# In the first head pair of an adaLN block, the next pair's projection starts in slot 1 with 8 matmuls a slot, and two modulation loads go ahead of the swap of Q

## The chip, the cores and the metric

The kernel runs as one program on all 8 cores of a Trainium2 chip. Cores 0 to 3 are one die, cores 4 to 7 the other. Each core works on half of the token tiles of one of the 4 batch entries, and the cores exchange nothing. The metric is the device time of the slowest core in microseconds; lower is better. Each core has a TensorE (PE) for matmuls, a VectorE (DVE), a ScalarE (ACT), a GpSimd (POOL), and a SyncE (SP) that here issues all transfers; every engine works its own queue strictly in order and waits on semaphores.

## What is computed

The reference, cut to what matters: attention and a feed-forward layer with top-2 LoRA experts, both behind a layer norm that is scaled, shifted and gated by a modulation computed from a condition vector.

```
mod = (silu(c) @ wmod).reshape(4, 6, 1, -1)
sa, ca, ga, sb, cb, gb = (mod[:, 0], ..., mod[:, 5])
h = layernorm(x) * (1 + ca) + sa
q, k, v = split_heads(h @ Wq.T), split_heads(h @ Wk.T), split_heads(h @ Wv.T)
attn = softmax(where(causal, q @ k.T, -inf) / sqrt(64))
x = x + ga * ((attn @ v) @ Wo.T + bo)
h = layernorm(x) * (1 + cb) + sb
x = x + gb * (h @ W.T + b + lora_top2(h))
```

x is 4 x 1024 x 1024, with 16 heads of width 64. Matmuls run on operands split into a high and a low part (X_hi, X_lo), so each product is three matmuls: hi times hi, hi times lo, lo times hi.

## The kernel before

The attention phase starts with a stretch of some 74 us in which x is loaded and normalized, transposed, and the first pair's projections are made. After it the 16 heads are worked as 8 pairs (loop n over PAIRS). A pair has 8 units (2 heads by 4 query tiles); unit u has 2, 4, 6 or 8 key tiles of 128. The units are pipelined over 11 slots j. In slot j:

- PE makes the scores of unit j (`scores`, L526), the transposes of the probabilities of unit j-2 (`transposes`, L554), in slots 1 and 3 the transposes of V, in even slots from 4 on the context of a finished pair of units (`context`, L569), and last a part of the next pair's projection (`project`, L588);
- DVE takes the row maximum of unit j (L1000), the normalization of unit j-1 (L1010), the low half of the transposed probabilities of unit j-2 (L1018), then pieces of other work: the low half of V (L1046), the low half of a projected Q or K (`qk_lo`, L1036 and L1039), and in slots 0, 2, 4 and 6 one step of the sum for the late modulation vectors (`late_sum`, L1060 and L1062);
- ACT makes the high halves of the transposed probabilities, the exponentials of unit j (L809), the high half of V (L865), the copy of a finished projection out of its bank (`copy_z`, L845), the high half of Q or K (L856), and the high halves of later projection weights (`later_w_hi`, L895);
- POOL makes the low halves of projection weights, W_lo (L499), one by one.

A projection unit is 24 matmuls of 512 columns into the one bank psX: Q (unit 0), two halves of K (units 1, 2) and two halves of V (units 3, 4). They fill what PE would otherwise wait. Which of them stands in which slot is written by hand in the table `PLAN` (L81): unit: (first slot, matmuls in each slot). `parts_of` (L152) reads it. In the first pair (n = 0) only the Q and K of pair 1 come from the table, since the first pair's own Q, K and half of V are made before slot 0. There, slot 0 holds the other half of V: 20 of its 24 matmuls stand ahead of the scores of unit 0 (FIRST_COVER), 4 behind them. Slots 1 and 2 of the first pair hold no projection.

Before scores of unit 0, Q must be swapped between partition halves by two transfers (`swap_q`, L409), which wait for the low half of Q. In SP's queue the first two late modulation loads (`load_late`, L400, into the two halves of late_w) stand behind this swap. `late_sum` of slot 0 needs the first of them, of slot 2 the second. Late_w also serves, before that, as the place of the first V weights (half 1) and of two of the sums of the early modulation (half 0); PE has read the last of these when `early_cols` stands at 3.

Of the kernel before, what the change touches and what calls it, by code (L numbers as in the profile page):

```python
# [72 lines left out]
QUNIT, V0 = 0, 3  # L73
QK = 3
ZMM = KT * 3
# [3 lines left out]
FIRST_UNITS = 4  # L79

PLAN = {3: (0, (24,)), 4: (1, (12, 12)), 0: (3, (12, 12)), 1: (5, (12, 12)), 2: (7, (8, 8, 8))}  # L81
assert all(sum(counts) == ZMM for _, counts in PLAN.values())

LATE_SLOTS = (0, 2, 4, 6)

# [32 lines left out]
MOD_GROUPS = ((0, 1, 2, 3), (4, 5), (6, 7))  # L118
# [17 lines left out]
def qk_place_of(pair, unit):  # L136

    return [u for u in order_of(pair) if u < QK].index(unit)
# [7 lines left out]
def planned(n, unit):  # L146

    pair = n if unit >= V0 else n + 1
    return None if pair == PAIRS or (pair == 0 and unit < FIRST_UNITS) else pair


def parts_of(n, slot):  # L152

    if n == PAIRS - 2 and slot in LAST_NEXT:
        unit, count = LAST_NEXT[slot]
        done = sum(c for t, (u, c) in LAST_NEXT.items() if u == unit and t < slot)
        return [(n + 1, unit, done, done + count)]
    if n == PAIRS - 1:
        done = sum(c for t, c in LAST_OWN.items() if t < slot)
        return [(n, V0, done, done + LAST_OWN[slot])] if slot in LAST_OWN else []  # L160
    if n == 0 and slot < 3:
        return [(n, V0 + 1, 0, ZMM)] if slot == 0 else []
    if n == PAIRS - 2 and slot > 2:
        return []
    return [(planned(n, unit), unit, sum(counts[:slot - first]), sum(counts[:slot - first + 1]))
            for unit, (first, counts) in PLAN.items()
            if 0 <= slot - first < len(counts) and planned(n, unit) is not None]


def ending(n, slot):  # L170

    for pair, unit, _, end in parts_of(n, slot):
        if end == ZMM:
            return pair, unit
    return None


def z_count(pair, unit):

    return val(pair, ZUNITS, order_of(pair).index(unit) + 1) if pair else FIRST_Z[unit]  # L180


def zs_count(pair, unit):

    return pair * ZUNITS + order_of(pair).index(unit) + 1 - QK


def val(n, per, count):

    return n * per + count  # L190
# [26 lines left out]
def attention_phase(nc, x, c, wearly, wlate, wqkv, wo, w, lb, bo, other_limit, mod_cols, identf, ones, ctxT, Wo, wo_at,  # L217
# [5 lines left out]
    with ExitStack() as ctx:  # L223
# [3 lines left out]
        def sem(name):  # L227
            return ctx.enter_context(nc.semaphore(name))
# [59 lines left out]
        def psum(name, shape):  # L288
# [19 lines left out]
        early_sum, early_cols, mod_ready, first_v_loaded = (  # L308
            sem("early_sum"), sem("early_cols"), sem("mod_ready"), sem("first_v_loaded"))
# [6 lines left out]
        z_done, zs_done, qkhi_done, qklo_done, qx_done = (  # L316
            sem("z_done"), sem("zs_done"), sem("qkhi_done"), sem("qklo_done"), sem("qx_done"))
# [18 lines left out]
        def late_slice(n, slot):  # L336

            return n * len(LATE_SLOTS) + LATE_SLOTS.index(slot)
# [46 lines left out]
        @block.sync  # L385
        def _(sp):
            def load_w(pair, part):
                n = 3 * pair + part
                if pair:

                    sp.wait_ge(w_ready, max(n - 1, 3))
                sp.dma_start(W_in[:, n % 2, :, :], wqkv[pair, part, :, :, :]).then_inc(w_in[n % 2], 16)

            def load_early(i):
                if i >= EARLY_RING:

                    sp.wait_ge(early_sum, i - EARLY_RING + 1)
                sp.dma_start(early_w[i % EARLY_RING][:, :], wearly[i, :, :]).then_inc(early_loaded[i % EARLY_RING], 16)

            def load_late(n, slot):  # L400
                i = late_slice(n, slot)
                if i >= 2:

                    sp.wait_ge(late_acc, i - 1)
                v, k = i // KT, i % KT
                sp.dma_start(late_w[:, i % 2, :], wlate[k * P:(k + 1) * P, (LATE[v] - GA) * E:(LATE[v] - GA + 1) * E]
                             ).then_inc(late_in[i % 2], 16)

            def swap_q(pair):  # L409

                par = pair % 2

                sp.wait_ge(qklo_done, val(pair, 2 * QK, 2 * qk_place_of(pair, QUNIT) + 2))
                sp.dma_start(Qx[par][0:D, :, :].bitcast(F32), Qs[par][D:P, :, :].bitcast(F32)).then_inc(qx_done, 16)
                sp.dma_start(Qx[par][D:P, :, :].bitcast(F32), Qs[par][0:D, :, :].bitcast(F32)).then_inc(qx_done, 16)

            sp.dma_start(c_in[:, :], c).then_inc(c_loaded, 16)
            sp.dma_start(limit[:, :], other_limit).then_inc(limit_loaded, 16)

            def load_x(half):  # L420
                for t in range(half * OWN, (half + 1) * OWN):
                    sp.dma_start(xn[:, t, :], x[t * P:(t + 1) * P, :]).then_inc(x_loaded[t], 16)

            load_x(OWN_HALF)
            load_w(0, 0)
            for i in GROUP_PIECES[0]:
                load_early(i)
            load_w(0, 1)
            sp.dma_start(first_v_in, wqkv[0, 2, :, :, :]).then_inc(first_v_loaded, 16)
            load_x(OTHER_HALF)  # L430
            for group in (1, 2):
                for i in GROUP_PIECES[group]:
                    load_early(i)
            load_w(1, 0)
            load_w(1, 1)
            swap_q(0)

            load_late(0, LATE_SLOTS[0])
            load_late(0, LATE_SLOTS[1])
            def load_wo(k):  # L440
                sp.dma_start(Wo_in[:, k:k + 2, :], wo[:, k:k + 2, :]).then_inc(wo_in[k // 2], 16)

            def load_tile(t):
                sp.dma_start(xt[t][:, :], x[t * P:(t + 1) * P, :]).then_inc(x_in[t], 16)

            for n in range(PAIRS - 1):
                load_w(n + 1, 2)
                if n + 2 < PAIRS:
                    load_w(n + 2, 0)
                load_late(n, LATE_SLOTS[2])  # L450
                if n + 2 < PAIRS:
                    load_w(n + 2, 1)
                load_late(n, LATE_SLOTS[3])
                if n == PAIRS - 3:

                    sp.wait_ge(gates_ready, ROWS)
                    sp.dma_start(bo_b[:, :], bo.broadcast_to([P, E])).then_inc(bo_in, 16)
                    sp.dma_start(LB_in[:, :], lb).then_inc(lb_in, 16)
                if n == PAIRS - 2:

                    sp.wait_ge(z_done, z_count(n + 1, V0 + 1))
                    for k in range(0, KT, 2):
                        load_wo(k)
                swap_q(n + 1)
                load_late(n + 1, LATE_SLOTS[0])
                load_late(n + 1, LATE_SLOTS[1])

            sp.wait_ge(z_done, z_count(PAIRS - 1, 1))
            load_tile(0)
            load_late(PAIRS - 1, LATE_SLOTS[2])  # L470

            sp.wait_ge(z_done, z_count(PAIRS - 1, V0))
            load_tile(1)

            sp.wait_ge(w_ready, 3 * PAIRS)
            sp.wait_ge(scores_done, val(PAIRS - 1, UNITS, 0))
            for i in range(WW_AHEAD):
                sp.dma_start(Ww_in[:, 2 * i:2 * i + 2, :], w[:, 2 * i:2 * i + 2, :]).then_inc(ww_in[i], 16)
            load_late(PAIRS - 1, LATE_SLOTS[3])
# [40 lines left out]
        def _(pe):  # L520
            def projection_operands(unit, k, product):
                which, half = UNIT_OF[unit]
                a, b = ((0, 0), (0, 1), (1, 0))[product]
                return W[a][:, which, k, :], hT[b][half][:, k, :]
# [62 lines left out]

            def project(pair, unit, lo, hi):  # L588
                if lo == 0:
                    if pair:  # L590

                        pe.wait_ge(zs_done, zs_count(pair, unit) - 1)
                    else:

                        pe.wait_ge(lnaff_done, len(FIRST_STEPS))
                    pe.wait_ge(w_ready, val(pair, 3, UNIT_OF[unit][0] + 1))
                for i in range(lo, hi):
                    weight, moving = projection_operands(unit, i // 3, i % 3)
                    out = psZ[:, :] if pair else first_bank[unit]
                    last = pe.matmul(out, weight, moving, start=i == 0, stop=i == ZMM - 1)  # L600
                if hi == ZMM:
                    last.then_inc(z_done, 1)
# [159 lines left out]
            for n in range(PAIRS):  # L762
                for j in range(SLOTS):
                    parts = parts_of(n, j)
                    if j == 0:

                        pair, unit, lo, hi = parts[0]
# [21 lines left out]
                    for part in parts:  # L789
                        project(*part)  # L790
# [1002 lines left out]
```

## Time and profile before

| | us |
|---|---|
| time, median of 3 runs | 569.27 (568.96 to 569.47) |
| the profiled execution, its own time | 569.05 |
| span of its slowest core (core 1) | 566.2 |
| spans of the other cores | 562.2 to 565.4 |
| mean granted TensorE clock of core 1 | 0.962 |
| first pair on core 1, from its scores of unit 0 to those of pair 1 | 79.12 to 124.98 |

Busy shares of the span on core 1: PE 89%, DVE 73%, ACT 48%, POOL 22%. A timeline row gives start and duration; a duration of a matmul overlaps the next one's by some tenths of a us, so that what one costs is read from the distance of the starts: 12 matmuls of 512 columns take 2.80 us at full clock. In square brackets stands how long the engine had been idle, and what released it. The granted clock is given as a share of 2.4 GHz: 1.00 is 2.4 GHz, 0.50 is 1.2 GHz.

### The profile page before, as it was taken

How to read it: one execution, taken by the hardware profiler on the slowest of the kernel's cores; microseconds unless marked ns; L12 is line 12 of the kernel's file. 1: busy time of each engine (PE TensorE's matmuls, PEld its weight loads, DVE VectorE, ACT ScalarE, POOL GpSimd, SP SyncE). 2: the span in 40 equal slices, each digit the busy share in tenths (PEclk: the TensorE clock that was granted, in tenths of full speed). 3: DMA queues.
4: the chain of work that ended last, by engine and by line, in shares of the span. 5: the costliest groups of instructions: out<-in, count | busy, mean ns of one | idle time of the engine just before them, and what ended most of it. 6: DMA issues, size and time to landing. Idle time of an engine off the chain costs nothing. (4 is left out here: it accounts for less than half of the span.)

```text
span 566.2 us, 7404 instructions; the slowest of 8 cores (562.2 to 566.2 us)
## 1 busy us (share of the span) xinstructions
PE 501.2 (89%) x2680; PEld 421.7 (74%) x2680; DVE 411.0 (73%) x719; ACT 272.9 (48%) x507; POOL 126.7 (22%) x65
## 2 busy tenths in 40 slices
PE   0577889999999999999999999999868999489995
PEld 0465667888887878887887888888746888389995
DVE  4999547756865985885787696586979839966654
ACT  1556655655564644664464556354294335213220
POOL 1034631111200301111111030110059506221110
PEclk9979897999999999999999999999977999979999
DMA  7995054602724352363171273118682009000011
GB/s 203 334 341 199 1 159 107 164 19 74 164 60 75 97 126 76 67 157 59 27 181 35 74 193 106 40 35 248 198 234 47 0 2 278 1 0 39 1 42 69
DMA packets 16291, 61.33 MB, mean 108 GB/s; under 512 B 2304, under 2 KB 2688, under 8 KB 15232
## 3 DMA queue, kind: packets, MB, share of 16 engines
q1 hardware_dynamic: 16256, 60.87, 39.0%
q8 instruction: 21, 0.34, 0.2%
q14 instruction: 14, 0.11, 0.1%
HBM read 54.57 MB, written 2.10 MB: 100 GB/s over the span
## 5 line engine op out<-in xcount | busy, mean ns | idle before, releaser
L600 PE MATMUL psX<-hT_hi,W_hi 128*128 128x512 f32 x280 | 114.9, 410 | 0.0
L600 PE MATMUL psX<-hT_lo,W_hi 128*128 128x512 f32 x280 | 110.6, 395 | 0.0
L600 PE MATMUL psX<-hT_hi,W_lo 128*128 128x512 f32 x280 | 110.6, 395 | 0.0
L499 POOL TENSOR_TENSOR W_lo<-W_in,W_hi 128x1024 fp32r<-128x1024 f32 x21 | 50.1, 2386 | 252.7 <-ACT W_hi L895 252.7
L821 ACT ACTIVATE PT_hi<-psT 128x512 fp32r<-128x512 f32 (+1 forms) x96 | 47.1, 525 | 61.4 <-PE psT L565 61.1
L600 PEld LDWEIGHTS psX<-hT_hi,W_lo 128*128 128x128 f32 x280 | 53.0, 189 | 11.5
L600 PEld LDWEIGHTS psX<-hT_lo,W_hi 128*128 128x128 f32 x280 | 53.3, 190 | 9.1
L600 PEld LDWEIGHTS psX<-hT_hi,W_hi 128*128 128x128 f32 x280 | 53.4, 191 | 9.0
L1010 DVE TENSOR_SCALAR Pb<-Pb,rinv 128x256 f32<-128x256 f32 (+1 forms) x64 | 58.2, 909 | 0.3
L1018 DVE TENSOR_TENSOR PT_lo<-psT,PT_hi 128x512 fp32r<-128x512 f32 (+1 forms) x96 | 54.2, 591 | 4.2 <-ACT PT_hi L821 4.0
L565 PE MATMUL psT<-identf,Pb 128*128 128x128 f32 x320 | 48.2, 281 | 6.9 <-DVE Pb L1010 4.3
L584 PE MATMUL psPV<-PT_hi,Vs 128*128 128x256 f32 x192 | 47.8, 286 | 1.7 <-DVE PT_lo L1018 1.7
L845 ACT ACTIVATE Zs<-psX 128x512 f32<-128x512 f32 x34 | 20.4, 599 | 56.9 <-PE psX L600 56.9
L1000 DVE TENSOR_REDUCE negmax<-psB 128x1 f32<-128x512 f32 (+1 forms) x32 | 30.4, 950 | 23.3 <-PE psB L550 23.2
L565 PEld LDWEIGHTS psT<-identf,Pb 128*128 128x128 f32 x320 | 37.1, 143 | 13.4 <-DVE Pb L1010 9.3
L585 PE MATMUL psPV<-PT_lo,Vs 128*128 128x256 f32 x192 | 45.2, 283 | 0.0
L1000 DVE TENSOR_REDUCE negmax<-psA 128x1 f32<-128x256 f32 (+1 forms) x32 | 22.1, 690 | 31.8 <-PE psA L550 31.3
L584 PEld LDWEIGHTS psPV<-PT_hi,Vs 128*128 128x128 f32 x192 | 37.1, 193 | 3.6 <-DVE PT_lo L1018 3.3
L1062 DVE SCALAR_TENSOR_TENSOR mod_acc<-late_w,c_silu,mod_acc 128x1024 f32<-128x1024 f32 x28 | 38.8, 1385 | 0.1
L585 PEld LDWEIGHTS psPV<-PT_lo,Vs 128*128 128x128 f32 x192 | 37.2, 194 | 0.0
L809 ACT ACTIVATE Pb<-psB,negmax 128x512 f32<-128x512 f32 (+1 forms) x32 | 29.0, 905 | 14.8 <-DVE negmax L1000 14.8
L809 ACT ACTIVATE Pb<-psA,negmax 128x256 f32<-128x256 f32 (+1 forms) x32 | 22.1, 691 | 24.9 <-DVE negmax L1000 24.9
(268 smaller groups left out, 1047.6 us busy)
## 6 DMA issues: line engine op xcount, KB each, us to landing
late_w<-in_wlate SPq DMA_DIRECT2D x32, 512.0 KB, 6.6
W_in<-in_wqkv SPq DMA_DIRECT2D x23, 512.0 KB, 5.2
early_w<-in_wearly SPq DMA_DIRECT2D x16, 512.0 KB, 18.7
Ww_in<-in_w SPq DMA_DIRECT2D x4, 1160.0 KB, 10.6
xn<-in_x SPq DMA_DIRECT2D x8, 512.0 KB, 14.1
Qx<-Qs SPq DMA_DIRECT2D x16, 256.0 KB, 3.7
Wo_in<-in_wo SPq DMA_DIRECT2D x4, 1024.0 KB, 11.0
xt<-in_x SPq DMA_DIRECT2D x4, 512.0 KB, 10.7
```

Source lines behind the costliest of these rows:

```text
L499: pool.tensor_tensor(out=W[1][:, part, :, :], in0=W_in[:, n % 2, :, :], in1=W[0][:, part, :, :].bitcast(F32), op=ALU.subtract).then_inc(w_ ...
L565: last = pe.transpose(psT[i % 2][:, t * P:(t + 1) * P], Pb[:, u % 2, (k0 + t) * P:(k0 + t + 1) * P], identf[:, :])
L584: pe.matmul(psPV[:, q], v, hi[:, k, q], start=k == 0, stop=False)
L585: last = pe.matmul(psPV[:, q], v, lo[:, k, q], start=False, stop=k == tiles - 1)
L600: last = pe.matmul(out, weight, moving, start=i == 0, stop=i == ZMM - 1)
L809: act.activation(Pb[:, u % 2, 0:width], psS[u % 2][:, 0:width], ACT.Exp, bias=negmax[:, u:u + 1], accum_out=rowsum[:, u:u + 1]).then_inc(e ...
L821: act.activation(hi[:, k0:k0 + nk, q:q + P], psT[i % 2][:, 0:nk * P].rearrange("p (k q) -> p k q", q=P), ACT.Copy).then_inc(pthi_done, 1)
L845: act.activation(z_copy(pair, unit)[:, :], psZ[:, :] if pair else first_bank[unit], ACT.Copy).then_inc(zs_done, 1)
L1000: dve.tensor_reduce(negmax[:, u:u + 1], psS[u % 2][:, 0:key_tiles(u) * P], AX.X, ALU.max, negate=True).then_inc(max_done, 1)
L1010: dve.tensor_scalar(Pb[:, u % 2, 0:width], Pb[:, u % 2, 0:width], rinv[:, u:u + 1], None, ALU.mult).then_inc(norm_done, 1)
L1018: dve.tensor_tensor(lo[:, k0:k0 + nk, q:q + P], psT[i % 2][:, 0:nk * P].rearrange("p (k q) -> p k q", q=P), hi[:, k0:k0 + nk, q:q + P].bit ...
L1062: ins = dve.scalar_tensor_tensor(out=acc[:, :], in0=late_w[:, i % 2, :], scalar=c_silu[:, k:k + 1], in1=acc[:, :], op0=ALU.mult, op1=ALU.add)
```

## The change

A second table gives the first pair a plan of its own: Q of pair 1 in slots 1 to 3 and the first half of K in slots 4 to 6, 8 matmuls in each slot (before: Q in slots 3 and 4, K in slots 5 and 6, 12 in each). The other half of K stays in slots 7 to 9. Slot 1 of the first pair now begins a projection into psX, so `project` waits there for the low half of the first pair's own Q, which is read out of the same bank. On SP, the late load of slot 2 goes right behind the two weight loads ahead of it, then SP waits for `early_cols` at 3 and issues the late load of slot 0, and the swap of Q comes behind both. No instruction is added or taken away on any engine but the wait on SP.

```
+FIRST_PLAN = {0: (1, (8, 8, 8)), 1: (4, (8, 8, 8)), 2: (7, (8, 8, 8))}
...
-    if n == 0 and slot < 3:
-        return [(n, V0 + 1, 0, ZMM)] if slot == 0 else []
+    if n == 0 and slot == 0:
+        return [(n, V0 + 1, 0, ZMM)]
...
-            for unit, (first, counts) in PLAN.items()
+            for unit, (first, counts) in (PLAN if n else FIRST_PLAN).items()
...
             load_w(1, 0)
             load_w(1, 1)
+            load_late(0, LATE_SLOTS[1])
+
+            sp.wait_ge(early_cols, len(MOD_GROUPS))
+            load_late(0, LATE_SLOTS[0])
             swap_q(0)
-
-            load_late(0, LATE_SLOTS[0])
-            load_late(0, LATE_SLOTS[1])
...
-                    if pair:
+                    if (pair, unit) == (1, QUNIT):
+
+                        pe.wait_ge(qklo_done, 2)
+                    elif pair:
```

PE, slots 1 and 2 of the first pair, before: the transposes of V (L619), the scores of unit 2 into psA, the transposes of unit 0 (which wait for DVE's normalization, norm_done), and the scores of unit 3.

```order
L619 MATMUL psPV<-identf,Zs 128x128 [waits zs_done]
L619 MATMUL psPV<-identf,Zs 128x128 x3
L547 MATMUL psA<-Ks_81,Qs_79 128x512 [waits exp_done,zs_done]
L548 MATMUL psA<-Ks_81,Qx_80 128x512
L547 MATMUL psA<-Ks_81,Qs_79 128x256
L548 MATMUL psA<-Ks_81,Qx_80 128x256
L550 MATMUL psA<-mask,ident 128x256
L565 MATMUL psT<-identf,Pb 128x128 [waits norm_done]
L565 MATMUL psT<-identf,Pb 128x128
L547 MATMUL psB<-Ks_81,Qs_79 128x512 [waits exp_done]
```

The same place after: 8 projection matmuls (5 are left out here) stand between the transposes of V and the scores of unit 2, and 8 more follow the transposes of unit 0.

```order
L624 MATMUL psPV<-identf,Zs 128x128 [waits zs_done]
L624 MATMUL psPV<-identf,Zs 128x128 x3
L605 MATMUL psX<-hT_hi_74,W_hi 128x512 [waits w_ready,qklo_done]
L605 MATMUL psX<-hT_lo_76,W_hi 128x512
L605 MATMUL psX<-hT_hi_74,W_lo 128x512
...
L549 MATMUL psA<-Ks_81,Qs_79 128x512 [waits exp_done,zs_done]
L550 MATMUL psA<-Ks_81,Qx_80 128x512
L549 MATMUL psA<-Ks_81,Qs_79 128x256
L550 MATMUL psA<-Ks_81,Qx_80 128x256
L552 MATMUL psA<-mask,ident 128x256
L567 MATMUL psT<-identf,Pb 128x128 [waits norm_done]
L567 MATMUL psT<-identf,Pb 128x128
```

The first two waits of the projection, for the weights (w_ready) and the low half of Q (qklo_done), have moved from slot 3 to slot 1.

SP, from the weight loads of pair 1 on, before:

```order
L392 DMA W_in<-in_wqkv 128x1024 [waits w_ready] x2
L414 DMA Qx_80<-Qs_79 64x1024 [waits qklo_done]
L415 DMA Qx_80<-Qs_79 64x1024
L406 DMA late_w<-in_wlate 128x1024 x2
L392 DMA W_in<-in_wqkv 128x1024 [waits w_ready] x2
```

And after:

```order
L393 DMA W_in<-in_wqkv 128x1024 [waits w_ready] x2
L407 DMA late_w<-in_wlate 128x1024
L407 DMA late_w<-in_wlate 128x1024 [waits early_cols]
L415 DMA Qx_80<-Qs_79 64x1024 [waits qklo_done]
L416 DMA Qx_80<-Qs_79 64x1024
L393 DMA W_in<-in_wqkv 128x1024 [waits w_ready] x2
```

The two late loads no longer wait behind the swap's wait for the low half of Q; the swap stands behind a wait for early_cols.

ACT, slots 3 and 4 of the first pair, before: the high half of V, the high half of pair 1's V weights, the transposed probabilities of unit 2, the exponential of unit 4, and the copy of Q.

```order
L865 ACTIVATE Vs<-psPV 128x8x64 [waits vt_done]
L895 ACTIVATE W_hi<-W_in 128x1024 [waits z_done,w_in1]
L821 ACTIVATE PT_hi_88<-psT 128x4x128 [waits tp_done]
L821 ACTIVATE PT_hi_88<-psT 128x2x128 [waits tp_done]
L809 ACTIVATE Pb,rowsum<-psA,negmax 128x256 [waits tp_done,max_done]
L845 ACTIVATE Zs<-psX 128x512 [waits vt_done,z_done]
```

And after:

```order
L870 ACTIVATE Vs<-psPV 128x8x64 [waits vt_done]
L850 ACTIVATE Zs<-psX 128x512 [waits vt_done,z_done]
L900 ACTIVATE W_hi<-W_in 128x1024 [waits z_done,w_in1]
L826 ACTIVATE PT_hi_88<-psT 128x4x128 [waits tp_done]
L826 ACTIVATE PT_hi_88<-psT 128x2x128 [waits tp_done]
L814 ACTIVATE Pb,rowsum<-psA,negmax 128x256 [waits tp_done,max_done]
L861 ACTIVATE Qs_82<-Zs 64x512 [waits zs_done]
```

The copy of Q moves from slot 4 to slot 3, and its high half from slot 5 to slot 4; on DVE its low half (L1036 before) moves with it from slot 5 to slot 4, ahead of that slot's late sum. The copy of the first half of K stays in slot 6.

## Rows read from the trace of the kernel before

**Rows 1.** Page and cores: busy; spans, clock; transfers, KB, us to landing.

```profile
PE 501.2 (89%) x2680; PEld 421.7 (74%) x2680; DVE 411.0 (73%) x719; ACT 272.9 (48%) x507; POOL 126.7 (22%) x65
...
core 1: 566.2 us, clock 0.962
core 2: 565.4 us, clock 0.962
...
late_w<-in_wlate SPq DMA_DIRECT2D x32, 512.0 KB, 6.6
```

**Rows 2.** Timeline of PE, core 1, first pair: start, duration, [idle <-releaser].

```profile
79.12 0.36 PE L547 MATMUL psA<-Ks,Qs 128*128 128x256 f32 x1 [0.25 <-issue]
...
81.44 0.48 PE L547 MATMUL psA<-Ks,Qs 128*128 128x512 f32 x1
...
84.91 0.44 PE L565 MATMUL psT<-identf,Pb 128*128 128x128 f32 x2 [2.41 <-DVE Pb L1010]
...
88.00 1.12 PE L565 MATMUL psT<-identf,Pb 128*128 128x128 f32 x4 [1.21 <-DVE Pb L1010]
...
94.30 0.28 PE L547 MATMUL psA<-Ks,Qs 128*128 128x256 f32 x1
...
106.03 0.44 PE L600 MATMUL psX<-hT_hi,W_hi 128*128 128x512 f32 x1
...
108.83 0.39 PE L547 MATMUL psB<-Ks,Qs 128*128 128x512 f32 x1
...
124.98 0.28 PE L547 MATMUL psA<-Ks,Qs 128*128 128x256 f32 x1
```

**Rows 3.** Windows, core 1: length, busy PE PEld DVE ACT POOL, PEclk, DMA, GB/s.

```profile
82.50:88.90 6.40, 2.67 (x12) 1.88 (x12) 4.65 (x10) 3.02 (x7) 0.19 (x1) 0.83 0.99 250
88.90:93.60 4.70, 4.70 (x14) 3.84 (x14) 3.65 (x7) 3.24 (x5) 0.12 (x1) 0.50 0.17 39
93.60:108.80 15.20, 15.20 (x91) 13.21 (x90) 12.18 (x19) 7.63 (x16) 4.64 (x2) 1.00 0.50 127
```

**Rows 4.** Timeline of DVE, core 1, first pair.

```profile
83.18 0.75 DVE L1060 TENSOR_SCALAR mod_acc<-late_w,c_silu 128x1024 f32<-128x1024 f32 x1 [3.00 <-DMA late_w<-in_wlate]
...
83.92 0.67 DVE L1000 TENSOR_REDUCE negmax<-psB 128x1 f32<-128x512 f32 x1
...
87.46 0.48 DVE L1010 TENSOR_SCALAR Pb<-Pb,rinv 128x512 f32<-128x512 f32 x1
...
89.45 1.21 DVE L1000 TENSOR_REDUCE negmax<-psB 128x1 f32<-128x1024 f32 x1
...
92.42 0.69 DVE L1046 TENSOR_TENSOR Vs<-psPV,Vs 128x512 fp32r<-128x512 f32 x1 [0.64 <-ACT Vs L865]
...
102.50 1.40 DVE L1036 SCALAR_TENSOR_TENSOR Qs<-Zs,Qs 64x512 fp32r<-64x512 f32 x2 [0.27 <-ACT Qs L856]
...
105.05 1.97 DVE L1010 TENSOR_SCALAR Pb<-Pb,rinv 128x512 f32<-128x512 f32 x1
...
107.27 1.27 DVE L1062 SCALAR_TENSOR_TENSOR mod_acc<-late_w,c_silu,mod_acc 128x1024 f32<-128x1024 f32 x1
```

**Rows 5.** Timeline of POOL and of SP's queue, core 1.

```profile
77.97 4.72 POOL L499 TENSOR_TENSOR W_lo<-W_in,W_hi 128x1024 fp32r<-128x1024 f32 x2 [6.32 <-ACT W_hi L895]
...
104.35 2.39 POOL L499 TENSOR_TENSOR W_lo<-W_in,W_hi 128x1024 fp32r<-128x1024 f32 x1 [8.49 <-ACT W_hi L895]
...
75.81 1.62 SPq L406 DMA_DIRECT2D late_w<-in_wlate  x2
```

**Rows 6.** Timelines of core 3, POOL and DVE: a late sum beside weight splits.

```profile
77.84 4.74 POOL L499 TENSOR_TENSOR W_lo<-W_in,W_hi 128x1024 fp32r<-128x1024 f32 x2 [6.44 <-ACT W_hi L895]
...
81.69 1.43 DVE L1060 TENSOR_SCALAR mod_acc<-late_w,c_silu 128x1024 f32<-128x1024 f32 x1 [1.64 <-DMA late_w<-in_wlate]
```

**Rows 7.** Timeline of PE, core 2: scores of unit 0, first pair and pair 1.

```profile
79.80 0.35 PE L547 MATMUL psA<-Ks,Qs 128*128 128x256 f32 x1
...
124.67 0.28 PE L547 MATMUL psA<-Ks,Qs 128*128 128x256 f32 x1
```

More of the change, by code:

```diff
@@ L81 @@
 PLAN = {3: (0, (24,)), 4: (1, (12, 12)), 0: (3, (12, 12)), 1: (5, (12, 12)), 2: (7, (8, 8, 8))}
-assert all(sum(counts) == ZMM for _, counts in PLAN.values())
+FIRST_PLAN = {0: (1, (8, 8, 8)), 1: (4, (8, 8, 8)), 2: (7, (8, 8, 8))}
+assert all(sum(counts) == ZMM for _, counts in (*PLAN.values(), *FIRST_PLAN.values()))
 LATE_SLOTS = (0, 2, 4, 6)
```

## The prediction, made before the changed kernel was run

> **What bounds the kernel now.** I read the page first: PE is busy 89% of the span, no other engine over 73% [rows 1], so what an edit is worth is what it takes from PE's idle or slow time on the slowest core. Then the cores: core 1 ends last with 566.2 us, core 2 with 565.4 [rows 1]. The edit touches the first pair alone, so I read PE's timeline there [rows 2]. The reader is to see two gaps ahead of the transposes of units 0 and 1, 2.41 and 1.21 us, both released by DVE's normalization. DVE's timeline says why the first is so long: DVE stood 3.00 us waiting for the first late load before it could do the late sum of slot 0 (83.18), and the row maximum of unit 1 came only at 83.92, though its scores were there at 81.3 [rows 4]. That load was issued at 75.81, behind the swap [rows 5]. Last the windows: from 82.5 to 88.9 PE is busy 2.67 of 6.40 us, and behind that the granted clock is 0.50, that is 1.2 GHz, from 88.9 to 93.6 [rows 3]. So slots 1 to 3 lose three ways: a late load, nothing to fill the gaps, and 4.7 us of matmuls at half clock. From slot 4 (94.30) to slot 7 (108.83) PE is never idle, with 12 fill matmuls a slot.
>
> **The late loads.** The first can now be issued when PE has read the early sums, some 9 us ahead of the swap, and the second about 40 us ahead of its use. Both are landed when DVE wants them; the 3.00 us wait goes. What is late next is the port between DVE and POOL. A normalization of 128x512 takes 0.48 us alone (87.46) and took 1.97 at 105.05, while POOL ran a W_lo from 104.35 to 106.74: it ended 0.28 us behind it [rows 4, 5]. Core 3 shows it for this very late sum: its load was there at 81.69, yet the sum took 1.43 instead of 0.75 us, until 83.12, with POOL's two W_lo ending at 82.58 [rows 6]. So these steps of DVE stand still while a W_lo runs. On core 1 the sum becomes ready at 80.15, just as the first of the two W_lo ends (77.97 plus half of 4.72 is 80.3 [rows 5]). I take it that it gets in between the two: 80.2 to 80.9. The second W_lo then runs to about 83.2, the row maximum of unit 1 (which reads PSUM) at 81.3, and the normalization of unit 0 waits for the port until 83.1 and ends at 83.4 (before: 84.85). The other order is a rival below.
>
> The swap moves behind a wait that is over before its own, so it costs nothing; it may land sooner for having no 1 MB issued behind it, at most the 0.25 us that PE waited at 79.12 [rows 2]. I take 0.
>
> **Slots 0 to 3, PE's own work.** Eight fill matmuls cost 1.87 us (12 take 2.80, from 106.03 to 108.83 [rows 2]). From the scores of unit 0 to those of unit 2: 2.32 (79.12 to 81.44). Then fill 1.87, scores of unit 2 0.90 (two matmuls of 512 columns, three of 256, and the change over), transposes of unit 0 0.18, fill 1.87, scores of unit 3 1.10 (four of 512 columns, one of 256, and the change over), transposes of unit 1 0.36, transposes of V 0.36, fill 1.87: 10.83 us, so slot 4 begins at 89.95. Does it wait in between? It reaches the transposes of unit 0 at 84.2, DVE is through at 83.4: 0.8 us to spare. It reaches those of unit 1 at 87.3; DVE's row maximum of unit 2 follows the scores at 84.3 and its normalization ends at 85.8. No wait. Before, the same stretch took 94.30 - 79.12 = 15.18. **Gain 4.35 us**, and 12 more matmuls are not yet counted. The first fill also needs Q's weights of pair 1: their W_lo is ready at 80.3, PE comes at 81.44. The second W_lo, 83.2, is needed in slot 4. With PE busy through slots 1 to 3, I expect the clock to stay at 2.4 GHz; the sum above already has it so.
>
> **Slots 4 to 6.** 24 fill matmuls stand here instead of 36: 12 x 0.2275 = 2.73 less, 11.80 instead of 14.53 us. But here DVE turns into the bound. First, the context of slot 4 needs the low half of V, whose chain from the scores of unit 3 (row maximum, exponential, both halves of V) took 89.45 to 93.11, 3.66 us [rows 4]. Unit 3's scores end at 87.5, so V is there at 91.2 and PE at 90.8: 0.4. From there DVE has, in order: the reciprocal 0.1, row maximum 0.35, normalization of unit 3 0.75, a wait of 0.3 for ACT, two low halves 1.0, the low half of Q 1.40 (L1036 [rows 4], new in this slot) behind its own 0.4 for ACT, the late sum 1.2 [rows 4], then of slot 5 0.1, 0.6, 0.35, 0.3 and 0.6: 7.5 us, to 98.7. PE wants the last of these (its transposes of unit 4 reuse that bank) at 98.2 and one more 0.37 later: 0.5 + 0.3. W_lo of pair 1's V now starts near 92 and can hold the low half of Q, by anything from 0 (no row shows this step beside a W_lo) to the 1.2 us left of it. I take 0.4, since the nearest rows are steps that were held [rows 4, 6]. Waits in all 0.4 + 0.8 + 0.4 = 1.6, bounds 0 and 2.0. **Gain 2.73 - 1.6 = 1.1 us**. By the Trainium skill (SBUF — State Buffer, section "SBUF: two separate sides"), the pair of ports that VectorE and GpSimd share is an exclusive lock, taken also by a VectorE step with two SBUF inputs, as the low half of Q is, against a GpSimd step that reads SBUF; by that alone the hold would be the full 1.2 and the time 0.3 to 0.5 us more than below. From slot 7 on nothing differs: the second half of K stands as before, and no load is late (the last one of the pair is issued near 95, takes 6.6 us [rows 1] and is summed near 103).
>
> **The sum.** 4.35 + 1.1 = 5.5 us on core 1: its first pair falls from 45.86 (79.12 to 124.98 [rows 2]) to 40.4. A cross check: pair 1 has the same work and 26 fill matmuls more, and even a first pair with no idle and full clock would save only some 7. Core 2 lost less before: 44.87 us [rows 7]. It began 0.7 later and would now end last: 79.80 + 40.4 + (565.4 - 124.67) = 560.9. So the span falls from 566.2 to 560.9. The profiled time is 569.05, 2.85 above its span, and 0.22 under the median 569.27: 560.9 + 2.85 + 0.22 = **564.0 us**. All later waits are relative to work before them, so the rest moves along.
>
> **Rivals.** (a) Port order: POOL's second W_lo gets in ahead of the late sum, which then ends at 83.1, as on core 3 [rows 6]. Row maximum of unit 1 at 83.2 instead of 81.3; the fills hide 0.5 of that, the rest arrives at the low half of V and slot 4: 1.4 us more, 565.4. For it: two W_lo stand back to back, and the margin is 0.1 us. (b) The clock falls all the same. PE rests little, but the stage ahead has gaps too. At 0.50, 4.70 us of work cost 2.35 too many [rows 3]: 566.3. (c) DVE's steps overlap better than I add them, no wait in slots 4 to 6: 562.4. For it: DVE was idle part of these slots before. (d) The fill does not fill: the W_lo for Q's weights comes late on PE's queue at slot 1, with the scores of unit 2 queued behind it. It has 1.1 us to spare; each us beyond costs one: 566 and more. Against: POOL had been idle 6.32 us before it [rows 5]. (e) Slower than before: the short waits in slots 4 to 6, now that each slot has a third less fill, bring the clock to 1.2 GHz there and keep it. Each us of busy PE at half clock costs 0.5, so it decides from 11 us of the first pair on; the pair before had about 7, between 82.5 and 93.6 [rows 3]. Three stretches as the one seen (7 us lost) give 570.8. The Trainium skill (TensorE: Matmul & The Clock Gate, section "A second HAM failure mode: psum-queue depth-cycling") tells of a kernel whose frequent short idles did this. Against: the stretch from 93.6 to 108.8 stayed at 1.00 [rows 3], and 1.6 us of waits in 14 is little.
>
> **How the numbers follow.** Forecast 0.50 (563.4 to 564.6); (a) 0.14; (b) 0.13; (c) 0.12; (d) 0.04; (a), (b) and (d) together, near no change, 0.04; (e) 0.03. The range goes from (c) to (b), with up to half a us more for the holds that no row prices: 562.2 to 566.8; it leaves out some 0.11; cut below (b), it would leave out 0.24. Over 0.2% faster (under 568.1; about what can be told from no change): 0.93; within 0.2%: 0.04; slower: 0.03.
>
> **What would show it.** DVE's late sum of slot 0 at 80.2 with no wait for a DMA; PE's gaps of 2.41 and 1.21 gone; slot 4 near 90, slot 7 near 103.5; granted clock 1.00 through slots 1 to 3; new short waits of PE for DVE in slots 4 and 6; the first pair 40 to 41 us on every core, so that cores differ less. Wrong if the pair stays over 43 us, or if a later pair grows.

## The result and the profile after

| | before | after |
|---|---|---|
| time, median of 5 runs each, us | 569.27 | 564.53 |
| ratio of the two, with its 95% interval | | 0.9916 (0.9897 to 0.9935) |
| the profiled execution, its own time | 569.05 | 564.11 |
| span of its slowest core | 566.2 (core 1) | 562.2 (core 4) |
| spans of the other cores | 562.2 to 565.4 | 558.5 to 561.7 |

The change makes the kernel 4.7 us faster; the forecast was 564.0 with a range of 562.2 to 566.8. (In some executions of every kernel here one die or both show a lower clock and the time is longer; the medians above count one such execution, of 611.59 us after the change, while the ratios, times, spans and lengths below leave such executions or cores out, as cores 6 and 7 in the trace of experiment 2, but for four of the nine executions of experiment 6, where one die is near a clock of 0.95.)

The page and the cores of after, against [rows 1]: PE and DVE are as busy as before, and the slowest core is another one, core 4.

```profile
PE 499.8 (89%) x2680; PEld 421.0 (75%) x2680; DVE 412.4 (73%) x719; ACT 272.5 (48%) x507; POOL 127.3 (23%) x65
...
late_w<-in_wlate SPq DMA_DIRECT2D x32, 512.0 KB, 5.4
...
core 4: 562.2 us, clock 0.965
```

The work is the same, so the shares of the page hardly move. The time to landing, 5.4 us here and 6.6 in [rows 1], is a median over all 32 late loads of another core; in the kernel before it lies between 5.0 and 6.8 from core to core, so nothing is read from it. What moved is in the first pair. PE's timeline of after, core 4, first pair (start, duration, then the idle time ahead with its releaser), against [rows 2]:

```profile
80.50 0.35 PE L549 MATMUL psA<-Ks,Qs 128*128 128x256 f32 x1
...
85.55 0.38 PE L567 MATMUL psT<-identf,Pb 128*128 128x128 f32 x2
...
91.35 0.28 PE L549 MATMUL psA<-Ks,Qs 128*128 128x256 f32 x1
...
92.67 0.36 PE L586 MATMUL psPV<-PT_hi,Vs 128*128 128x256 f32 x1
...
98.78 0.39 PE L549 MATMUL psA<-Ks,Qs 128*128 128x512 f32 x1
...
100.40 0.41 PE L567 MATMUL psT<-identf,Pb 128*128 128x128 f32 x2 [0.65 <-DVE PT_lo L1023]
...
100.91 0.39 PE L586 MATMUL psPV<-PT_hi,Vs 128*128 128x256 f32 x1
...
104.74 0.39 PE L549 MATMUL psB<-Ks,Qs 128*128 128x512 f32 x1
...
120.87 0.28 PE L549 MATMUL psA<-Ks,Qs 128*128 128x256 f32 x1
```

The transposes of unit 0 (85.55) have nothing in brackets any more; before, 2.41 us of idle stood there, and 1.21 ahead of those of unit 1. Slot 0 begins at 80.50, slot 4 at 91.35, slot 7 at 104.74, the next pair at 120.87: 10.85, 13.39 and 16.13 us. The one idle row over 0.3 us is new, in slot 6.

A wait can also hide between two rows that have no bracket, since the durations of matmuls overlap; the starts show it. The context of slot 4 (92.67) begins 1.32 us behind that slot's scores (91.35), the context of slot 6 (100.91) 2.13 us behind its scores (98.78). Before, it was 0.94 (95.24 less 94.30 [rows 2]) and 0.95 (104.11 less 103.16), core 1:

```profile
95.24 0.36 PE L584 MATMUL psPV<-PT_hi,Vs 128*128 128x256 f32 x1
...
103.16 0.39 PE L547 MATMUL psA<-Ks,Qs 128*128 128x512 f32 x1
...
104.11 0.36 PE L584 MATMUL psPV<-PT_hi,Vs 128*128 128x256 f32 x1
```

So PE lost 0.4 us in slot 4, of which no row of its timeline is marked as idle, and 1.2 in slot 6.

The windows of the same stretch (length, busy time of PE, PEld, DVE, ACT, POOL, granted clock, DMA share, GB/s), against [rows 3]:

```profile
80.50:84.00 3.50, 3.50 (x19) 2.84 (x20) 2.73 (x5) 1.20 (x4) 3.50 (x2) 1.00 0.31 89
84.00:91.35 7.35, 7.35 (x41) 6.05 (x39) 6.83 (x11) 4.33 (x11) 0.71 (x1) 1.00 0.54 172
91.35:104.74 13.39, 12.50 (x76) 10.48 (x75) 12.47 (x20) 8.79 (x18) 4.86 (x2) 1.00 0.52 150
```

PE is busy without a gap from slot 0 to slot 4, and the clock stays at 2.4 GHz. In slots 4 to 6 DVE is busy 12.47 of 13.39 us and PE 12.50: both are nearly full, though not at a bound, for experiment 6 takes another 1.0 us off the slots from 4 on.

DVE on the same core, against [rows 4]:

```profile
81.59 0.86 DVE L1065 TENSOR_SCALAR mod_acc<-late_w,c_silu 128x1024 f32<-128x1024 f32 x1
...
82.63 0.69 DVE L1005 TENSOR_REDUCE negmax<-psB 128x1 f32<-128x512 f32 x1
83.24 1.61 DVE L1015 TENSOR_SCALAR Pb<-Pb,rinv 128x256 f32<-128x256 f32 x1
...
91.83 0.69 DVE L1051 TENSOR_TENSOR Vs<-psPV,Vs 128x512 fp32r<-128x512 f32 x1 [0.63 <-ACT Vs L870]
...
94.97 2.13 DVE L1041 SCALAR_TENSOR_TENSOR Qs<-Zs,Qs 64x512 fp32r<-64x512 f32 x2 [0.20 <-ACT Qs L861]
```

POOL, and under it SP's queue, both of core 4, against [rows 5]:

```profile
79.51 5.20 POOL L501 TENSOR_TENSOR W_lo<-W_in,W_hi 128x1024 fp32r<-128x1024 f32 x2 [7.28 <-ACT W_hi L900]
...
93.37 2.46 POOL L501 TENSOR_TENSOR W_lo<-W_in,W_hi 128x1024 fp32r<-128x1024 f32 x1 [8.66 <-ACT W_hi L900]
```

```profile
36.99 29.67 SPq L407 DMA_DIRECT2D late_w<-in_wlate  x2
76.17 0.53 SPq L415 DMA_DIRECT2D Qx<-Qs  x1
```

SP issues one late load at 36.99; the merged row ends with the second one, which is issued at 66.34 and lasts 0.33, 9.8 us ahead of the swap. The late sum of slot 0 waits for no load: it stands at 81.59, right behind a row maximum. POOL's two W_lo take 5.20 us together (4.72 before [rows 5]), and the sum, in their midst, took 0.86 instead of 0.75: it got in between them (on all eight cores the two W_lo take 5.18 to 5.21 us). The normalization behind the next row maximum took 1.61 us and ended at 84.85, 0.14 behind the end of the second W_lo (79.51 plus 5.20).

The first pair on every core, us from its scores of unit 0 to those of pair 1, cores 0 to 7:

```
before  46.22 45.86 44.87 43.96 43.97 44.09 44.11 45.65
after   40.36 40.37 40.35 40.34 40.37 40.38 40.32 40.37
```

Pairs 1 to 6 have the lengths of before on all cores, within 0.08 us (44.95 for pair 1, 47.73 for pair 2, and so on), and each of the experiments leaves them alone too. So the measure of an experiment is the first pair's length, which is far steadier than the time.

The last pair is not as steady. From its scores of unit 4 to those of unit 6 a core takes either some 13.5 or some 15.1 us, and the cores of one execution differ in it. The end of this stretch on cores 0 and 1 of before, the same work at two clocks:

```profile
434.01:437.58 3.57, 3.57 (x17) 2.88 (x16) 3.57 (x6) 0.78 (x2) 3.57 (x2) 1.00 0.01 2
...
433.70:438.83 5.13, 5.13 (x16) 4.03 (x16) 5.08 (x7) 0.78 (x2) 5.13 (x3) 0.67 0.01 2
```

On core 1 the granted clock is 0.50 for part of it, on core 0 it stays at 1.00, though PE was busy only 0.23 of 2.00 us shortly before on both (from 431.70 on core 1, from 432.01 on core 0). Some of the 1.6 us comes back behind it: to the end of the pair's last context a core with the short stretch is 1.0 us ahead. In the profiled executions 2 of 8 cores before have the short one (0 and 7), none after, 4 in experiment 1, 2 of 6 in experiment 2, none in 3, 1 in 4, and 6 in each of 5 and 6. No run here shows what decides it.

Beside the first pair's length stands, for each kernel, the mean span of its cores over all executions: 564.16 before (184 cores, standard error 0.12), 560.58 after (36, 0.21). The mean fell by 3.6 us, and the first pair by 4.5 on the mean of the cores. In the profiled executions the rest is found: the last pair takes 0.3 more, the stage ahead of slot 0 and the last stage 0.3 each. So here a mean span tells a change of the first pair only to within about 1 us, whatever its standard error.

### The profile page after: what moved, and what is told of

It reads as the page before. It is cut to its first block and busy times, and to the rows that moved or that the text cites. A ratio compares the mean times of both kernels' runs of the same rounds, so it can differ in the third digit from the quotient of the medians.

```text
span 562.2 us, 7404 instructions; the slowest of 8 cores (558.5 to 562.2 us)
## 1 busy us (share of the span) xinstructions
PE 499.8 (89%) x2680; PEld 421.0 (75%) x2680; DVE 412.4 (73%) x719; ACT 272.5 (48%) x507; POOL 127.3 (23%) x65
```

## The experiments

**1. The plan alone.** The FIRST_PLAN stays, and SP's order is that of before. It tells how much of the gain is the loads'.

```
             load_w(1, 1)
-            load_late(0, LATE_SLOTS[1])
+            swap_q(0)
 
-            sp.wait_ge(early_cols, len(MOD_GROUPS))
             load_late(0, LATE_SLOTS[0])
-            swap_q(0)
+            load_late(0, LATE_SLOTS[1])
```

> The new plan of the first pair alone; the two late loads are issued behind the swap of Q again. Theory (each part takes away one of the three losses, and TensorE's fill in slots 1 to 3 keeps the clock up): DVE still waits 2.5 to 3 us for the load in slot 0, TensorE waits about 0.8 us ahead of the transposes of unit 0 and 0.1 ahead of those of unit 1, the granted clock stays at 1.00, and the first pair takes 42.4 us (before 45.9 on the slowest core, changed kernel 40.4): time 566.5. Rival (the gain is all of the load; fill in slots 1 and 2 only moves matmuls from slots 3 to 6): first pair 43.5 us or more, time 568 or more, and the clock falls to 0.50 somewhere between slots 3 and 5.

Measured: a first pair of 42.49 us on core 0 and 41.63 to 42.13 on the others; times 565.48 and 564.61, where 566.5 was expected; mean span 560.73 (36 cores, 0.24). DVE's late sum on core 0, then PE, and under it the windows of that core:

```profile
82.18 0.75 DVE L1064 TENSOR_SCALAR mod_acc<-late_w,c_silu 128x1024 f32<-128x1024 f32 x1 [3.17 <-DMA late_w<-in_wlate]
```

```profile
83.91 0.44 PE L566 MATMUL psT<-identf,Pb 128*128 128x128 f32 x2 [0.73 <-DVE Pb L1014]
...
92.26 0.36 PE L585 MATMUL psPV<-PT_hi,Vs 128*128 128x256 f32 x1 [0.98 <-DVE Vs L1050]
```

```profile
79.00:84.00 5.00, 4.27 (x24) 3.23 (x23) 1.69 (x5) 0.93 (x3) 2.64 (x2) 1.00 0.86 244
84.00:88.00 4.00, 4.00 (x24) 3.32 (x25) 3.07 (x6) 2.95 (x8) 0.00 (x0) 1.00 0.94 221
88.00:92.00 4.00, 3.28 (x18) 2.35 (x17) 3.37 (x6) 2.60 (x6) 0.00 (x0) 1.00 0.15 36
```

DVE still waits 3.17 us for the load, but PE feels 0.73 of it at the transposes of unit 0, and 0.98 at the context of slot 4, whose low half of V is late. The fill hides the rest, and the clock stays at 1.00. The 0.98 was not expected. It stands on all eight cores, and on cores 2 to 7, where DVE's wait was shorter (1.73 us on core 5), PE has no wait at the transposes of unit 0 and only this one. So the loads are worth 1.3 to 2.1 us once the plan is there (42.49 less 40.36 on core 0, 41.63 to 42.13 less 40.3 on the others).

**2. The loads alone.** The kernel before, with SP's part of the change.

```
             load_w(1, 1)
+            load_late(0, LATE_SLOTS[1])
+
+            sp.wait_ge(early_cols, len(MOD_GROUPS))
+            load_late(0, LATE_SLOTS[0])
             swap_q(0)
-
-            load_late(0, LATE_SLOTS[0])
-            load_late(0, LATE_SLOTS[1])
```

> The two late loads ahead of the swap alone; slots 1 and 2 of the first pair hold no projection, slots 3 to 6 hold 12 matmuls each. Theory: DVE's late sum of slot 0 runs with no wait for its load, TensorE still idles about 1.1 us ahead of the transposes of unit 0 and 0.9 ahead of those of unit 1, which is too little for the clock to fall; no waits in slots 4 to 6 but 0.9 us for the low half of V; first pair 41.2 us, time 565.4, so that the plan is worth only 0.8 us on top. Rival (TensorE's idle share in slots 1 to 3 is what counts, and the fill is what keeps the clock): a stretch at 0.50 stays behind slot 2 and costs 1.2 to 2.4 us, first pair 42.5 to 43.5, time 567 to 568.

Measured: 41.22 to 41.30 us on cores 0 to 5; time 563.9 where 565.4 was expected, ratio to before 0.9924 (0.9899 to 0.9949); mean span 560.54 (50 cores, 0.15). Core 4, the slowest of those six: PE, then DVE's late sum, then the windows.

```profile
83.71 0.44 PE L566 MATMUL psT<-identf,Pb 128*128 128x128 f32 x2 [1.01 <-DVE Pb L1011]
...
85.63 0.66 PE L566 MATMUL psT<-identf,Pb 128*128 128x128 f32 x4 [0.42 <-DVE Pb L1011]
...
90.89 0.36 PE L585 MATMUL psPV<-PT_hi,Vs 128*128 128x256 f32 x1 [0.37 <-DVE Vs L1047]
```

```profile
80.42 0.86 DVE L1061 TENSOR_SCALAR mod_acc<-late_w,c_silu 128x1024 f32<-128x1024 f32 x1
```

```profile
84.00:88.00 4.00, 3.58 (x22) 2.76 (x21) 4.00 (x8) 1.98 (x4) 0.00 (x0) 1.00 0.74 184
88.00:92.00 4.00, 3.63 (x25) 3.12 (x24) 3.37 (x8) 3.67 (x8) 0.89 (x1) 1.00 0.23 78
```

Without any fill the two gaps shrink from 2.41 and 1.21 to 1.01 and 0.42, and the clock stays at 1.00. The loads alone bring the pair to 41.3, the plan takes 0.9 more. The parts do not add: from core 1's 45.86, the loads alone give 4.6, the plan alone 3.7, both together 5.5. Each alone takes away the half-clock stretch, and that can be saved once only: it is 2.35 us (half of 4.70 [rows 3]) of the 2.8 by which the two parts' sum exceeds both together. In the time the plan's 0.9 us cannot be seen: 563.9 is no worse than the 564.5 of both parts. The first pair's length tells the two apart, the time of the slowest core does not.

**3. Both loads behind early_cols.** Does the load at 37 us, far ahead of its use, disturb the stage before the attention?

```
             load_w(1, 1)
-            load_late(0, LATE_SLOTS[1])
-
             sp.wait_ge(early_cols, len(MOD_GROUPS))
             load_late(0, LATE_SLOTS[0])
+            load_late(0, LATE_SLOTS[1])
             swap_q(0)
```

> The changed kernel with both late loads behind the wait for early_cols, so that no late load is under way at 37 us, while the early modulation pieces are being read. Theory (the load at 37 us is last in its queue and disturbs nothing; the 0.5 us by which the changed kernel missed the forecast is the scatter of when a core reaches slot 0): first pair 40.4 us, same time as the changed kernel within 0.4 us. Rival (the load at 37 us shares bandwidth with what the stage ahead waits for, and cores reach slot 0 some 0.5 us later for it): time 0.4 to 0.8 us lower, 563.9.

Measured: a pair of 40.34 to 40.38; times 564.98 and 564.27; mean span 560.23 (36 cores, 0.18) against 560.58 (0.21). SP's queue on core 4 shows both loads together, still 9.6 us ahead of the swap:

```profile
64.69 0.81 SPq L407 DMA_DIRECT2D late_w<-in_wlate  x2
74.27 0.53 SPq L415 DMA_DIRECT2D Qx<-Qs  x1
```

A difference of 0.35 with an error of 0.28 is not one. The load at 37 us costs nothing that can be seen here. Slot 0 begins between 77.15 and 80.84 us on the eight cores of this run, between 77.72 and 80.50 after, and between 77.59 and 79.80 before: that scatter is no matter of the early load.

**4. Two more matmuls in slot 5.** Slot 6's transposes wait 0.65 us for DVE in the changed kernel. The first half of K gets 10 matmuls in slot 5 and 6 in slot 6, to test that this wait is DVE's and is hidden by fill ahead of it.

```
-FIRST_PLAN = {0: (1, (8, 8, 8)), 1: (4, (8, 8, 8)), 2: (7, (8, 8, 8))}
+FIRST_PLAN = {0: (1, (8, 8, 8)), 1: (4, (8, 10, 6)), 2: (7, (8, 8, 8))}
```

> The changed kernel with the first half of K as 8, 10 and 6 matmuls in slots 4, 5 and 6 instead of 8, 8, 8: two matmuls (0.45 us) move from behind TensorE's wait for DVE in slot 6 to ahead of it. Theory (DVE bounds slots 4 to 6, and the wait ahead of the transposes of unit 4 is real idle): that wait falls from 0.65 to about 0.2 us, the pair from 40.4 to 39.9 to 40.0, time 0.4 us lower. Rival (DVE's chain itself starts from scores that come later by the two matmuls, so the wait moves along): the wait stays at 0.6 or comes back one slot later, time the same.

Measured: 39.88 to 39.94 us on all cores, times 563.87 and 564.63, mean span 560.04 (40 cores, 0.17); neither can tell the 0.4 us that was expected. On core 5, the slowest:

```profile
100.77 0.41 PE L567 MATMUL psT<-identf,Pb 128*128 128x128 f32 x2 [0.21 <-DVE PT_lo L1023]
```

0.46 us for two matmuls (two take 0.47 by [rows 2]): what is moved ahead of the wait comes off the pair in full. PE had to wait for DVE in slot 6 whatever it did before, so work done before the wait is free and work done behind it is not.

**5. The port.** The low half of Q took 2.13 us in slot 4 instead of 1.40, beside the W_lo at 93.37. Here ACT makes the high half of those weights one slot later (slot 4 in place of 3), so that the W_lo comes later.

```
 HI_SLOTS = {3: (1, 2), 5: (2, 0), 10: (2, 1)}
+FIRST_HI_SLOTS = {4: (1, 2), 5: (2, 0), 10: (2, 1)}
...
-                    if j in HI_SLOTS and n + HI_SLOTS[j][0] < PAIRS:
-                        later_w_hi(n + HI_SLOTS[j][0], HI_SLOTS[j][1])
+                    his = HI_SLOTS if n else FIRST_HI_SLOTS
+                    if j in his and n + his[j][0] < PAIRS:
+                        later_w_hi(n + his[j][0], his[j][1])
```

> The changed kernel with the high half of pair 1's V weights made one slot later in the first pair (slot 4 instead of 3), so that POOL's W_lo comes behind the low half of Q instead of over it. The trace of the changed kernel has that low half at 2.13 us beside a W_lo, 1.40 elsewhere. Theory (the port hold is what lengthens it): it takes 1.40 us again and the wait ahead of the transposes of unit 4 shrinks from 0.65 by some tenths; but SP's next weight load and the late load behind it wait for this W_lo, so the late sum of slot 6 now waits for its load by 2 to 4 us, and the row maximum of unit 7 and the transposes of unit 6 behind it: first pair 41.5 to 42.5 us instead of 40.4, time about 566. Rival (the low half is long because its operands come late, not for POOL): it stays at 2.1 us, and the pair near 40.4.

Measured: a pair of 41.53 to 42.61 us, 1.2 to 2.3 longer than in the changed kernel and where it was expected; the one execution took 564.45, where about 566 was expected, and its mean span is 560.89 (8 cores, 0.39). Core 3, the slowest: DVE, then POOL, SP's queue and PE.

```profile
94.58 1.41 DVE L1043 SCALAR_TENSOR_TENSOR Qs<-Zs,Qs 64x512 fp32r<-64x512 f32 x2
...
96.02 1.28 DVE L1069 SCALAR_TENSOR_TENSOR mod_acc<-late_w,c_silu,mod_acc 128x1024 f32<-128x1024 f32 x1
...
98.21 1.51 DVE L1017 TENSOR_SCALAR Pb<-Pb,rinv 128x256 f32<-128x256 f32 x1
...
106.77 1.28 DVE L1069 SCALAR_TENSOR_TENSOR mod_acc<-late_w,c_silu,mod_acc 128x1024 f32<-128x1024 f32 x1 [3.90 <-DMA late_w<-in_wlate]
```

```profile
96.11 3.46 POOL L502 TENSOR_TENSOR W_lo<-W_in,W_hi 128x1024 fp32r<-128x1024 f32 x1 [11.39 <-ACT W_hi L901]
```

```profile
99.60 0.33 SPq L394 DMA_DIRECT2D W_in<-in_wqkv  x1
99.97 0.43 SPq L408 DMA_DIRECT2D late_w<-in_wlate  x1
```

```profile
100.47 0.41 PE L568 MATMUL psT<-identf,Pb 128*128 128x128 f32 x2 [0.66 <-DVE PT_lo L1025]
...
110.16 1.04 PE L568 MATMUL psT<-identf,Pb 128*128 128x128 f32 x6 [1.87 <-DVE Pb L1017]
```

Away from the W_lo the low half of Q takes 1.41 us again: the 0.73 was the port's. But the hold moved along, to the normalization of unit 4 (1.51 us for a step of 128x256 that takes 0.34 in experiment 6, below, where no W_lo runs beside it), and the wait of slot 6 stayed at 0.66. I had expected that wait to shrink, and it did not. The rest is SP's: the refill of the weights' place waits for that W_lo, and the late load for slot 6 is queued behind the refill. It is issued at 99.97, 19.4 us behind the start of slot 0 (80.53 on this core), against some 15.7 in the changed kernel (96.23, slot 0 at 80.50), and DVE waits 3.90 us for it; PE gets 1.87 of that in slot 8.

**6. A plan fitted to the waits.** From where DVE was seen to be late, the fill goes to the slots ahead of those waits: 12 in slot 3, which covers the low half of V at slot 4, 12 in slot 5 for slot 6, 9 in slot 7.

```
-FIRST_PLAN = {0: (1, (8, 8, 8)), 1: (4, (8, 8, 8)), 2: (7, (8, 8, 8))}
+FIRST_PLAN = {0: (1, (6, 6, 12)), 1: (4, (8, 12, 4)), 2: (7, (9, 8, 7))}
```

> The changed kernel with a plan fitted to the waits that its trace shows: Q as 6, 6, 12 in slots 1 to 3 (the scores of unit 3, which the low half of V waits for, come 0.9 us sooner), the first half of K as 8, 12, 4 in slots 4 to 6 (four matmuls ahead of the wait for DVE in slot 6), the second as 9, 8, 7. Theory (the 1.4 us of waits in slots 4 to 6 are order, not load): the waits ahead of the context of slot 4 and of the transposes of unit 4 go to 0 and 0.1, the first pair falls from 40.4 to 39.0 to 39.2, time 1.2 us lower than the changed kernel, 563.3. Rival (DVE's sum of work in slots 3 to 6 is the bound, so waits come back in slot 7 or 8): first pair 39.9 as with K 8, 10, 6 alone, time 564.1.

Measured: 39.31 to 39.37 us on all cores, nearer to the plan's theory than to its rival and some 0.2 above it; time 563.3 (median of nine executions, 561.57 to 568.41), ratio to before 0.9924 (0.9886 to 0.9961); the profiled one took 561.57. The mean span is 558.31 (78 cores, 0.15), 2.3 under that of after and 5.9 under before. On core 0, the slowest, PE's timeline with its only idle row, and the low half of Q, which is as long as in the changed kernel:

```profile
79.07 0.35 PE L549 MATMUL psA<-Ks,Qs 128*128 128x256 f32 x1
...
98.76 0.41 PE L567 MATMUL psT<-identf,Pb 128*128 128x128 f32 x2
...
109.66 1.06 PE L567 MATMUL psT<-identf,Pb 128*128 128x128 f32 x8 [0.24 <-DVE PT_lo L1023]
...
118.40 0.28 PE L549 MATMUL psA<-Ks,Qs 128*128 128x256 f32 x1
```

```profile
93.39 2.06 DVE L1041 SCALAR_TENSOR_TENSOR Qs<-Zs,Qs 64x512 fp32r<-64x512 f32 x2 [0.21 <-ACT Qs L861]
...
97.68 0.34 DVE L1015 TENSOR_SCALAR Pb<-Pb,rinv 128x256 f32<-128x256 f32 x1
```

The waits go though the hold stays: moving PE's work, not DVE's, is what pays. By the first pair (1.0 us shorter) and by the spans this is the best of the kernels. The medians, 563.3 and 564.5, lean the same way, but their intervals overlap. That the mean span fell by 2.3 where the pair fell by 1.0 is not explained by the plan. In the profiled executions 0.8 of the rest is the last pair, whose short stretch 6 of the 8 cores have here and none in the changed kernel, and 0.5 is when the cores reach slot 0. The same two hide the opposite differences: the pairs of experiments 1 and 5 are 1.5 and 1.8 us longer than the changed kernel's on the mean of the cores, and their mean spans 0.2 and 0.3.

## Why the prediction was right, point by point

- **The late sum.** As forecast, it waits for no load, and it got the port between the two W_lo, not behind them, on all eight cores; rival (a) did not happen. The normalization of unit 0 was then held until the second W_lo was done and ended 4.35 us behind the start of slot 0 (84.85 less 80.50), where the working had 4.28. PE reached its transposes at 85.55, 0.7 behind that.
- **Slots 0 to 3.** 10.85 us against 10.83, with no wait of PE.
- **The clock.** 1.00 from slot 0 to slot 7, as the sum had it; rivals (b) and (e) did not happen. Experiments 1 and 2 show more than the forecast said: either part alone keeps it, even with gaps of 1.01, 0.42 and 0.37 us left.
- **The swap and the early load.** Taken at 0. Experiment 3 shows nothing measurable for the early load, which is issued 50 us ahead of its use (the late sum of slot 2, at 87.35) and not 40. No run moves the swap alone; after the change no idle over 0.15 us stands ahead of the scores of unit 0 on any core, where [rows 2] have 0.25.
- **Slots 4 to 6.** 13.39 us against 11.80 plus 1.6. By the starts, PE lost 0.4 us ahead of slot 4's context, where 0.4 was taken, and 1.2 in slot 6, where 0.8 of DVE's own work and 0.4 of hold were taken. The 1.2 is right by luck in its parts: the low half of Q was held 0.73 us (2.13 less 1.40 [rows 4]), inside the bounds of 0 and 1.2, so that DVE's own work left some 0.5 (an estimate: 1.2 less 0.73, as DVE has no idle row from the low half of Q to the step that PE waits for). Experiment 5 shows that the 0.73 is the port's. The hold is nearly what was left of the W_lo: 0.86 us, from 94.97 to its end at 95.83 (93.37 plus 2.46). The rule of the Trainium skill (SBUF — State Buffer, section "SBUF: two separate sides"), that the pair of ports is an exclusive lock, agrees with this row and with the 3.46 us W_lo of experiment 5. The 1.2 that was set beside it was too much because less of the W_lo was left than the working had. Rival (c) did not happen.
- **Rival (d)**, the fill's own weights late: no. PE's first fill at 82.79 has no wait.
- **The first pair.** 40.4 forecast, 40.32 to 40.38 on all eight cores: the differences between cores, up to 2.3 us before, came from this place and are gone.
- **What was off.** The span: 560.9 was forecast, 562.2 measured. The step that missed is "it began 0.7 later and would now end last: 79.80". The sum took the cores' arrivals at slot 0 from the one execution before. In the execution after, core 4 came at 80.50, 0.7 us later than that, and its stretch behind the first pair was longer by 0.6 (562.2 less 120.87 is 441.33, against 565.4 less 124.67, 440.73). Against that, the profiled time stood 1.9 us above its span and not 2.85, and 0.4 under the median and not 0.22. So 564.53 is 0.5 above 564.0; the error is scatter that one trace does not show, and a term for it should have stood in the sum. "The rest moves along" holds for pairs 1 to 6; in the last pair cores 0 and 7 lost 1.0 us to the clock that they had not lost before, which does not show in the time, as neither ends last. A small slip: three stretches of 2.35 us on 564.0 give 571, not the 570.8 of rival (e).
- **The cross check**, some 7 us less with no idle and full clock, stands too: experiment 6, with one idle of 0.24 us left, is 6.5 under core 1's 45.86.

## What to carry to other kernels

When a gap has two causes (here a transfer that is late and nothing to fill the wait), the causes can share their price, above all where the gap also costs the clock: price each with the other gone, and don't add the two. When fill can be moved, put it ahead of the waits for the second engine that are left, by the rows, and not in equal parts; that brought 1.0 us with no other edit. And where cores start a stage apart, compare the stage core by core: its length was steady to 0.08 us wherever DVE did not wait for a late load, while the time of the slowest core could not tell 0.9. Compare the stages that you did not touch as well: the last pair's two lengths look like a gain of 0.8 us in experiment 6.

## What the runs showed of the hardware

- A step of VectorE that waits for the port does get in between two GpSimd steps that stand back to back: W_lo 5.20 us for two instead of 4.72, with a late sum of 0.86 inside. And GpSimd is itself held: one W_lo took 3.46 us in experiment 5 against 2.39 [rows 5], 1.07 more, where a late sum had started 0.09 us ahead of it (96.02, 1.28 us long). Moving the W_lo there moved the hold to another victim (1.51 us for a normalization of 0.34) rather than ending it.
- The clock bore more idle than I had thought from the trace of before. There a stretch with PE busy 2.67 of 6.40 us was followed by 4.7 us at 0.50 [rows 3]; in experiments 1 and 2 idles of 0.37 to 1.01 us, with PE busy 3.28 to 3.63 of 4.00, left it at 1.00, and so did a single idle of 1.87 us in experiment 5.
- The same program at the same place can run at either clock. In the last pair, with the same work, some cores run a stretch at 0.50 and others do not (a mean of 0.67 over 5.13 us against 1.00 over 3.57), which makes a core 1.0 us later at the end of that pair's contexts.
- The same point of the same program, slot 0 of the first pair, is reached between 76.8 and 81.0 us over all cores and kernels seen. With the first pair alike on all cores, this scatter, the two lengths of the last pair and the scatter of the last stage (67.7 to 68.7 us after the change) are what now decides which core ends last.
